# Attention and mixture-of-experts layer on one core: residual rows on GpSimd, and a reordered item loop

## The chip, the cores and the metric

One core of a Trainium2 chip runs the whole kernel. The metric is the device time of one execution in microseconds, as the median of a few runs. One execution was also taken with the profiler.

## The reference

The input is x of 8 sequences, 256 positions and 128 features. Two sublayers follow each other, each as x = x + layernorm(f(layernorm(x))).

```python
# first sublayer: a gated delta rule, 16 heads of 8, scanned over 256 positions
x = x + _layernorm(_L0_attn_ref(_layernorm(x), ...))
# second sublayer, the one that matters here: 8 experts, the best 2 for each row
normed = _rmsnorm(x, norm_weight)
probs = softmax(normed @ router_weight.T)
topk_w, topk_idx = top_k(probs, 2);  topk_w = topk_w / sum(topk_w)
for e in range(8):
    gate, up = split(normed @ gate_up_weight[e].T)          # 352 each
    out_e = (silu(gate) * up) @ down_weight[e].T
    moe_out = moe_out + combine[..., e, None] * out_e
return x + clip(residual_alpha, -0.5, 2.0) * moe_out
```

The inputs are 2048 rows of 128, so 4096 pairs of a row and an expert.

## The kernel before, in words

The attention sublayer takes the first 185 us or so and is not touched. Then the router picks two experts a row on DVE, TensorE sorts the 4096 pairs by expert with products of one-hot matrices, and DVE turns that into lists: `src` (which row stands at each place), `dest` (where each result goes), `item_ei` (the expert of an item) and `item_ti` (its tile). The sorted rows form NP = 32 tiles of 128 rows. A tile that spans several experts is worked on once for each, so there are NT = 39 items. All of this is written out by hand: every engine has its own program, and semaphores order them.

For an item j the engines do this:

- GpSimd gathers each tile's rows with one indirect DMA (L1051) into one of RG = 8 buffers `xg`, and scatters each finished tile with another (L1059). Scatter i stands behind gather i + 16 (`LEAD`) in its program and waits for result i + 7 (`y_kept`). Gather j waits until tile j - 8 has been turned. After gather 31 only scatters are left.
- TensorE turns tile j + 1 (`turn`, L1702), forms item j's gate and up products (`gate_up`, L1717: six products, each as two passes) and then the down product of item j - 1 (`down`, L1727). The number of the item's tile is read from memory into a register (`tile_of_item`, L1705) ahead of the gate products and behind the previous down product. Items 3 to 26 run in a loop of eight items an iteration; the rest are written out.
- ScalarE copies the expert's weights into one of two buffers each, `gu_cur` (L787, 128x704) and `down_cur` (L791, 128x384), and takes the gate through Silu (`gate`, L799). The copy for the down product of item j + 1 waits for a down product to end. It runs in a loop of two items an iteration.
- DVE moves the turned row into `xgT` (`rows`, L1441), multiplies gate by up (`hide`, L1447) and merges the down product into its tile of `y_all` (`result`, L1458). Its program is written out.

Besides this DVE has other work between the items. At the start come the limits by which `result` keeps only an item's own rows (L1424 to L1434). In each of items 1 to 4 it writes four of the 16 residual rows `h_all` (L1474), (x - mean)/std of the row block. After item 4's share it works out the router's weights in nine small instructions (L1477 to L1485), each waiting for the one before, and from item 5 on it writes one of 32 diagonals (L1495) an item, which hold these weights.

After the last scatter has landed, SyncE reads the rows back, and TensorE adds the residual rows and the weighted results (L1762 to L1772). ScalarE and DVE then apply the last layernorm, and the output leaves.

Of the kernel before, what the change touches and what calls it, by code (L numbers as in the profile page):

```python
# [47 lines left out]
XR = 16  # L48
WARM_UP = 5
# [118 lines left out]
def build(nc, x, Wq, bq, Wk, bk, Wv, bv, q_conv, k_conv, v_conv, Wa, ba, Wb, bb, Wg, bg,  # L168
          gn_scale, gn_bias, Wo, bo, norm_w, router_t, gu_t, down_t, res_alpha, conv_rows, head_mask, batch_mask, out):
    ctx = ExitStack()  # L170
    with ctx:
# [162 lines left out]
        gu_cur = states_flat[:, 2 * P:2 * P + 2 * GU].rearrange("p (k n) -> p k n", k=2)  # L334
        down_cur = wx[:, :, :].rearrange("p t d -> p (t d)")[:, 0:6 * P].rearrange("p (k j n) -> p k j n", k=2, j=3)
# [178 lines left out]
        def _(act):  # L514
# [270 lines left out]
            def copy_gu(j, k, e):  # L785

                nc.scalar.copy(gu_cur[:, k, :], gu_w[:, bass.ds(e, 1), :].rearrange("p a n -> p (a n)")  # L787
                               ).then_inc(gu_cur_ready, 1)

            def copy_down(j, k, e):  # L790
                nc.scalar.copy(down_cur[:, k].rearrange("p j n -> p (j n)"),  # L791
                               down_w[:, bass.ds(e, 1)].rearrange("p a j n -> p (a j n)")).then_inc(down_cur_ready, 1)
# [12 lines left out]
            e0, e1 = expert(0), expert(1)  # L805
            copy_gu(0, 0, e0)
            copy_gu(1, 1, e1)
            copy_down(0, 0, e0)
            gate(0, 0, True)
            copy_gu(2, 0, expert(2))  # L810
            copy_down(1, 1, e1)
            for j in (1, 2):
                e_gu, e_down = expert(j + 2), expert(j + 1)
                gate(j, j % 2, j == 1)
                copy_gu(j + 2, j % 2, e_gu)
                act.wait_ge(down_psum, j)
                copy_down(j + 1, (j + 1) % 2, e_down)
            with act.Fori(0, (NT - 5) // 2) as it:
                for k in (1, 0):
                    j = it * 2 + (4 - k)  # L820
                    e_gu, e_down = expert(j + 2), expert(j + 1)
                    gate(j, k)
                    copy_gu(j + 2, k, e_gu)
                    act.wait_ge(down_psum, j)
                    copy_down(j + 1, 1 - k, e_down)
            e_last = expert(NT - 1)
            gate(NT - 2, 1)
            act.wait_ge(down_psum, NT - 2)
            copy_down(NT - 1, 0, e_last)
            gate(NT - 1, 0)  # L830
# [17 lines left out]
        def _(pool):  # L848
# [198 lines left out]
            for j in range(NP + LEAD):  # L1047
                if j < NP:
                    if j >= RG:
# [3 lines left out]
                                          ).then_inc(xg_in[j % RG], 16)  # L1053
                i = j - LEAD
# [761 lines left out]
```

## Time and profile before

| | |
|---|---|
| median of 3 runs | 331.51 us (330.56 to 331.74) |
| profiled execution, its own time | 331.65 us |
| its span, first to last instruction | 329.8 us |
| mean granted clock of TensorE | 0.912 of full speed |
| busy: TensorE, DVE, ACT, GpSimd | 269.6, 249.8, 196.6, 226.6 us |
| the items' stage | about 217 to 310 us |

Busy times and shares are of the span; the 1.85 us between the span and the execution's own time lie around it. In the profile PE is TensorE, PEld its weight loads, ACT ScalarE, POOL GpSimd and SP SyncE; a q behind a name is that engine's sequencer. Start times count from the first instruction.

### The profile page before, as it was taken

To read this page: it belongs to the slowest core of one execution; us is meant where nothing else is said; L and a number is where in the kernel's file an instruction comes from. 1 tells how busy PE (TensorE), PEld (TensorE's weight loads), DVE (VectorE), ACT (ScalarE), POOL (GpSimd) and SP (SyncE) were. 2 spreads that over 40 slices of the span, in tenths; PEclk is the share of its full clock that TensorE was granted. 3 is DMA by queue.
4 is the path that set the end of the run, shared out by engine and by line. 5 is a ranking of instruction groups with operands and counts; after the bars stand their busy time and mean duration, and the time that the engine had idled before them with its cause. 6 is when DMAs were issued, how large, how long until landed. Compare 5 with 4: busy or idle time off the path is not lost.

```text
span 329.8 us, 5850 instructions
## 1 busy us (share of the span) xinstructions
PE 269.6 (82%) x1447; PEld 196.0 (59%) x1448; DVE 249.8 (76%) x696; ACT 196.6 (60%) x568; POOL 226.6 (69%) x328
## 2 busy tenths in 40 slices
PE   7999689949865089998998891469699999999883
PEld 5344244435633066556676570458699999999663
DVE  4653969999999999999999598878645556654215
ACT  1467769682443424665565499856366667777324
POOL 2535549999999999999996295477427777754400
PEclk9999799999959569997979876599989999999998
DMA  7442434411000150010114550311101111111084
GB/s 187 89 140 83 130 116 123 143 52 45 0 1 0 44 131 19 18 31 1 34 34 94 140 245 25 104 48 50 40 11 57 48 56 49 48 50 34 33 256 129
DMA packets 34539, 24.20 MB, mean 73 GB/s; under 512 B 12688, under 2 KB 32144, under 8 KB 34384
## 3 DMA queue, kind: packets, MB, share of 16 engines
q1 hardware_dynamic: 31296, 19.43, 20.4%
q0 software_dynamic: 2144, 4.46, 4.4%
q8 instruction: 10, 0.16, 0.2%
q10 hardware_dynamic: 1072, 0.01, 0.2%
q14 instruction: 17, 0.14, 0.1%
HBM read 15.24 MB, written 8.65 MB: 72 GB/s over the span
## 4 chain that ended last, share of the span: by engine, by line
DVE 34%; PE 29%; issue 6%; ACT 6%; DMA 3%; DVEq 1%; POOL 0%; POOLq 0%; ACTq 0%; SPq 0%
PE banks L1717 16%; DVE banks L1272 8%; DVE banks L1254 7%; PE banks L1727 7%; DVE outer L1263 4%; DVE ring L1240 4%; PE banks L1772 2%; PE banks L1673 2%; ACT qs L766 2%; DVE banks L1218 2%; DVE ring L1213 1%; ACT xn L757 1%; DVE ring L1184 1%; DMA gateT<-expert_rows 1%; DVE banks L1190 1%
## 5 line engine op out<-in xcount | busy, mean ns | idle before, releaser
L1645 PE MATMUL banks<-slots_buf,ident 128*128 128x256 f32 (+3 forms) x236 | 58.8, 397 | 16.0 <-POOL slots_buf L119 15.7
L1717 PE MATMUL banks<-slots_buf,states 128*128 (+2 forms) x468 | 60.5, 280 | 3.1 <-DVE slots_buf L1441 1.4
L1645 PEld LDWEIGHTS banks<-slots_buf,ident 128*128 128x128 f32 x236 | 40.1, 206 | 35.2 <-issue 14.9
L1717 PEld LDWEIGHTS banks<-slots_buf,states 128*128 128x128 f32 (+1 forms) x468 | 54.9, 185 | 5.4 <-issue 4.3
L1447 DVE TENSOR_TENSOR slots_buf<-slots_buf,banks 128x384 f32<-128x384 f32 x39 | 21.6, 554 | 34.5 <-ACT slots_buf L799 33.8
L1575 PE MATMUL banks<-front 128*128 128x512 f32 x96 | 44.5, 614 | 3.9 <-ACT qs L628 3.2
L1059 POOL DMA_INDIRECT expert_rows<-ring,dest x32 | 31.4, 981 | 23.0 <-DVE ring L1458 18.2
L1051 POOL DMA_INDIRECT us<-expert_inputs,src x32 | 31.1, 971 | 16.3 <-issue 8.5
L119 POOL TENSOR_TENSOR slots_buf<-states,qn 128x256 f32<-128x256 f32 x59 | 37.7, 678 | 1.4 <-DVE us L1254 1.3
L1727 PE MATMUL banks<-wx,slots_buf 128*128 128x128 f32 (+1 forms) x234 | 33.4, 279 | 2.8 <-issue 2.8
L799 ACT ACTIVATE slots_buf<-banks 128x384 f32<-128x384 f32 x39 | 19.2, 491 | 27.3 <-PE banks L1717 27.3
L705 ACT ACTIVATE outer<-banks,gc 128x64 f32<-128x64 f32 x30 | 11.3, 377 | 39.7 <-DVE ring L1240 39.7
L1575 PEld LDWEIGHTS banks<-front 128*128 128x128 f32 x96 | 18.1, 195 | 27.6 <-issue 25.9
L1727 PEld LDWEIGHTS banks<-wx,slots_buf 128*128 128x128 f32 (+1 forms) x234 | 29.8, 195 | 3.4 <-issue 3.1
L787 ACT COPY states<-raw 128x704 f32 x39 | 30.0, 770 | 3.0 <-DVE item_ti L1409 2.8
L1272 DVE TENSOR_REDUCE banks<-outer 128x32 f32<-128x288 f32 (+1 forms) x62 | 25.5, 461 | 0.1
L1254 DVE TENSOR_REDUCE banks<-ring 128x32 f32<-128x288 f32 x60 | 24.7, 462 | 0.2 <-DVE ring L1240 0.2
L1263 DVE TENSOR_TENSOR outer<-raw,banks 128x256 f32<-128x256 f32 x62 | 23.3, 422 | 0.1
L1240 DVE TENSOR_TENSOR ring<-wx,banks 128x256 f32<-128x256 f32 x62 | 23.3, 423 | 0.0
L1538 PE MATMUL banks<-slots_buf,ident 128*128 128x448 f32 (+1 forms) x64 | 18.2, 446 | 5.5 <-POOL slots_buf L967 3.1
L791 ACT COPY wx<-front 128x384 f32 x39 | 20.0, 512 | 2.5 <-PE banks L1727 2.3
L135 POOL TENSOR_TENSOR slots_buf<-us,aq_low 128x96 f32<-128x96 f32 (+6 forms) x52 | 19.5, 415 | 0.0
(274 smaller groups left out, 559.2 us busy)
## 6 DMA issues: line engine op xcount, KB each, us to landing
qkv_scratch<-qs SPq DMA_DIRECT2D x12, 256.0 KB, 2.3
raw<-qkv_scratch SPq DMA_DIRECT2D x6, 512.0 KB, 3.2
raw<-_ffn_gate_up_weight_dram SPq DMA_DIRECT2D x1, 2816.0 KB, 10.2
x_all<-in_L_attn_x_dram SPq DMA_DIRECT2D x4, 256.0 KB, 4.7
front<-n_L_ffn_down_weight_dram SPq DMA_DIRECT2D x2, 512.0 KB, 5.0
o_scratch<-qs SPq DMA_DIRECT2D x8, 128.0 KB, 1.8
slots_buf<-o_scratch SPq DMA_DIRECT2D x8, 128.0 KB, 2.5
expert_inputs<-qs SPq DMA_DIRECT2D x4, 256.0 KB, 2.3
```

Source lines behind the costliest of these rows:

```text
L119: eng.tensor_tensor(slots[:, s].rearrange("p (c r) d -> p c r d", r=C), states[:, c0:c1, s * D:(s + 1) * D].unsqueeze(2).broadcast_to([P, ...
L787: nc.scalar.copy(gu_cur[:, k, :], gu_w[:, bass.ds(e, 1), :].rearrange("p a n -> p (a n)")).then_inc(gu_cur_ready, 1)
L1051: gp.indirect_dma_start(out=xg[:, j % RG, :], out_offset=None, in_=nm_d, in_offset=bass.IndirectOffsetOnAxis(ap=src[:, j:j + 1], axis=0)). ...
L1059: gp.indirect_dma_start(out=y_d, out_offset=bass.IndirectOffsetOnAxis(ap=dest[:, i:i + 1], axis=0), in_=y_all[:, i, :], in_offset=None).th ...
L1240: v.tensor_tensor(ws[:, c % (2 * RING), :, rows, 0:D], wx[:, tok, :].unsqueeze(2).broadcast_to([P, C, DL, D]), state_psum(c).rearrange("p ...
L1254: v.tensor_reduce(dst, ws[:, c % (2 * RING), :, rows, :], AX.X, ALU.add).then_inc(scan, 1)
L1263: v.tensor_tensor(outer[:, c % 2, a * DL * D:(a + 1) * DL * D, 0:C].rearrange("p (d e) i -> p d e i", d=DL), kd[c // CH][:, c % CH].unsque ...
L1272: v.tensor_reduce(state_psum(c + 1)[:, half], outer[:, c % 2, half, 0:C + (c > 0)], AX.X, ALU.add).then_inc(scan, 1)
L1575: ins = mm(banks[:, bank_of(g, w), :], w_tap[:, w, k, :], x_pad[:, b0:b0 + TG, k + h * SH:k + (h + 1) * SH], start=(k == 0), stop=(k == KW ...
L1645: mm(output_rows(n, s), ident[:, :], slot_rows(slots, s, first_row(s)), start=(s == 0), stop=(not last_block and s == SLOTS - 1)).then_inc ...
L1717: ins = mm(banks[0:m, bank, q * P:(q + 1) * P], gu_cur[:, k, at + h0:at + h0 + m], rhs, start=True, stop=True)
L1727: ins = mm(banks[:, 5 + k, 0:P], hidden[0:m, k, q * P:(q + 1) * P], down_cur[0:m, k, q, :], start=(q == 0), stop=(q == 2))
```

## The change

The 16 residual rows are written by GpSimd, one after each of gathers 4 to 19. The nine instructions of the weights are spread over items 1 to 5, and the diagonals start one item later. TensorE turns tile j + 1 between the gate half and the up half of item j, and reads the next item's tile number behind item j's products, ahead of the down product. `gu_cur` and `down_cur` have three buffers each, so that ScalarE copies gate and up weights three items ahead and the down copy waits for nothing of its own. The loops of TensorE and ScalarE are written out. The reciprocal of std is taken earlier on DVE.

```diff
+KC = 3
+H_AT = 4
-        gu_cur = states_flat[:, 2 * P:2 * P + 2 * GU].rearrange("p (k n) -> p k n", k=2)
-        down_cur = ...[:, 0:6 * P].rearrange("p (k j n) -> p k j n", k=2, j=3)
+        gu_cur = states_flat[:, 0:KC * GU].rearrange("p (k n) -> p k n", k=KC)
+        down_cur = ...[:, 0:3 * KC * P].rearrange("p (k j n) -> p k j n", k=KC, j=3)
 # ScalarE
-            with act.Fori(0, (NT - 5) // 2) as it:
-                for k in (1, 0):
-                    j = it * 2 + (4 - k)
-                    e_gu, e_down = expert(j + 2), expert(j + 1)
-                    gate(j, k)
-                    copy_gu(j + 2, k, e_gu)
-                    act.wait_ge(down_psum, j)
-                    copy_down(j + 1, 1 - k, e_down)
+            for j in range(NT):
+                if j + KC < NT:
+                    of_item[j + KC] = expert(j + KC)
+                gate(j, j % 2, j < 2)
+                if j + 1 < NT:
+                    copy_down(j + 1, of_item.pop(j + 1))
+                if j + KC < NT:
+                    copy_gu(j + KC, of_item[j + KC])
 # GpSimd, behind gather j
+                i = j - H_AT
+                if 0 <= i < T:
+                    if i == 0:
+                        pool.wait_ge(std_h_ready, 2)
+                    gp.tensor_scalar(h_all[:, i, :], x_all[:, i, :], x_neg[:, i:i + 1], std_h[:, i:i + 1],
+                                     ALU.add, ALU.mult).then_inc(h_ready, 1)
 # DVE
+            dve.wait_ge(std_h_ready, 1)
+            v.reciprocal(std_h[:, :], std_h[:, :]).then_inc(std_h_ready, 1)
-                if j == 1:
-                    dve.wait_ge(std_h_ready, 1)
-                    own.link(v.reciprocal(std_h[:, :], std_h[:, :]))
-                for i in range((j - 1) * TG, j * TG):
-                    v.tensor_scalar(h_all[:, i, :], ...).then_inc(h_ready, 1)
-            dve.wait_ge(exp_done, 2)
-            own.link(v.tensor_reduce(r_s[:, 5, :], r_p[:, :, :], AX.X, ALU.add))
...
+                if j == 1:
+                    dve.wait_ge(exp_done, 2)
+                    own.link(v.tensor_reduce(r_s[:, 5, :], r_p[:, :, :], AX.X, ALU.add))
+                    own.step(v.reciprocal(r_s[:, 5, :], r_s[:, 5, :]))
+                if j == 2:
+                    own.wait()
+                    own.link(v.tensor_tensor(r_s[:, 3, :], r_s[:, 3, :], r_s[:, 5, :], ALU.mult))
+                    own.step(v.tensor_tensor(r_s[:, 4, :], r_s[:, 5, :], r_s[:, 3, :], ALU.add))
...
+                c = j - 6
 # TensorE
+            turn(0)
+            t = 0
+            for j in range(NT):
+                gate_up(j, t)
+                if j + 1 < NT:
+                    t = tile_of_item(j + 1)
+                if j:
+                    down(j - 1)
+            down(NT - 1)
 # and in gate_up, behind the three gate products
+                    if at == 0 and j + 1 < NP:
+                        turn(j + 1)
```

## Rows read from the trace of the kernel before

**Rows 1.** Busy us (and instructions) by stretch, then TensorE's granted clock, DMA share, GB/s

```profile
219.20:234.00 14.80, 13.12 (x108) 12.04 (x108) 12.37 (x44) 9.88 (x20) 11.31 (x12) 1.00 0.19 54
234.00:240.60 6.60, 4.49 (x26) 4.28 (x27) 3.39 (x12) 2.26 (x4) 1.01 (x2) 0.79 0.07 20
...
250.20:291.70 41.50, 41.02 (x363) 40.27 (x362) 24.71 (x77) 29.88 (x58) 31.75 (x33) 1.00 0.17 52
```

**Rows 2.** Order of time, TensorE in item 12; then item 38 to the last result

```profile
250.09 0.27 PE L1702 MATMUL banks<-ident,us 128*128 128x128 f32 x1
250.21 1.49 PE L1717 MATMUL banks<-slots_buf,states 128*128 x12
...
252.20 0.27 PE L1702 MATMUL banks<-ident,us 128*128 128x128 f32 x1
...
306.07 1.49 PE L1717 MATMUL banks<-slots_buf,states 128*128 x12
...
309.83 0.35 DVE L1458 SCALAR_TENSOR_TENSOR ring<-banks,limit,ring 128x128 f32 x1 [0.89 <-PE banks L1727]
```

**Rows 3.** Order of time around the weights' arithmetic, DVE and TensorE

```profile
232.17 0.28 DVE L1477 TENSOR_REDUCE r_s<-r_p 128x16 f32<-128x128 f32 x1
232.49 0.25 DVE L1478 RECIPROCAL r_s<-r_s 128x16 f32<-128x16 f32 x1
...
235.03 0.56 DVE L1447 TENSOR_TENSOR slots_buf<-slots_buf,banks 128x384 f32<-128x384 f32 x1 [0.68 <-DVE weight L1485]
...
237.13 2.26 PE L1717 MATMUL banks<-slots_buf,states 128*128 x12 [0.42 <-DVE slots_buf L1447]
```

**Rows 4.** TensorE's sequencer loading item 13's tile number, and the products that need it

```profile
L1705 PEldq TENSOR_LOAD <-item_ti x1: 427/427/427, 251.2 to 251.2; - x1
...
252.35 1.59 PE L1717 MATMUL banks<-slots_buf,states 128*128 x12
```

**Rows 5.** Order of time, the first three items

```profile
217.45 1.57 PE L1717 MATMUL banks<-slots_buf,states 128*128 128x128 f32 x12 [0.54 <-DVE slots_buf L1441]
...
219.58 0.55 DVE L1447 TENSOR_TENSOR slots_buf<-slots_buf,banks 128x384 f32<-128x384 f32 x1
...
221.23 0.34 DVE L1441 TENSOR_SCALAR slots_buf<-banks,normw_sb 128x128 f32<-128x128 f32 x1
...
222.45 1.49 PE L1717 MATMUL banks<-slots_buf,states 128*128 x12
```

**Rows 6.** Order of time, gathers 0, 4, 15, 17 and 31, the last scatter, and what they need

```profile
212.89 0.18 DVE L1398 TENSOR_SCALAR src<-src_f 128x32 int32<-128x32 f32 x1
...
213.90 1.12 POOL L1051 DMA_INDIRECT us<-expert_inputs,src  x1 [4.27 <-DVE src L1398]
...
216.62 0.30 PE L1702 MATMUL banks<-ident,us 128*128 128x128 f32 x1 [1.16 <-DMA us<-expert_inputs,src]
...
219.33 0.94 POOL L1051 DMA_INDIRECT us<-expert_inputs,src  x1 [0.31 <-issue]
...
233.12 0.95 POOL L1051 DMA_INDIRECT us<-expert_inputs,src  x1 [0.30 <-issue]
...
245.95 0.97 POOL L1051 DMA_INDIRECT us<-expert_inputs,src  x1 [0.31 <-issue]
...
281.96 0.97 POOL L1051 DMA_INDIRECT us<-expert_inputs,src  x1 [0.30 <-issue]
...
310.49 0.97 POOL L1059 DMA_INDIRECT expert_rows<-ring,dest  x1 [0.30 <-DVE ring L1458]
```

**Rows 7.** Rows of 128x128 on GpSimd (ns min/median/max) and DVE; a plain DMA on GpSimd

```profile
L1014 POOL TENSOR_SCALAR wx<-slots_buf,gn_ab x6: 443/538/622, 187.9 to 192.6; 128x128 f32<-128x128 f32 x6
...
L1474 DVE TENSOR_SCALAR kn<-x_all,x_neg,std_h 128x128 f32<-128x128 f32 x16 | 4.4, 359 | 0.0
...
59.01 0.79 POOL L971 DMA_DIRECT2D ab_bh<-ab_scratch  x1
```

More of the change, by code:

```diff
@@ L333, in build @@
         xgT = slots_buf[:, o1 + 6 * P:o1 + (6 + XR) * P].rearrange("p (k n) -> p k n", k=XR)
[L334 to L335 removed]
+        gu_cur = states_flat[:, 0:KC * GU].rearrange("p (k n) -> p k n", k=KC)
+        down_cur = wx[:, :, :].rearrange("p t d -> p (t d)")[:, 0:3 * KC * P].rearrange("p (k j n) -> p k j n", k=KC, j=3)
         y_all = ring[:, 0:NP * P].rearrange("p (t n) -> p t n", t=NP)
@@ L1465, in _ @@
             rows(2)
[L1466 to L1488 removed]
+            t = tile_of_item(0)
+            for j in range(1, NT):
                 hide(j, j % 2)
@@ L1492, in _ @@
                     rows(j + 2)
-                c = j - 5
-                if c < FT:
+                if j == 1:
[6 more added lines that the diff above has]
+                    own.step(v.tensor_tensor(r_s[:, 4, :], r_s[:, 5, :], r_s[:, 3, :], ALU.add))
+                if j == 3:
+                    own.wait()
+                    own.step(v.reciprocal(r_s[:, 4, :], r_s[:, 4, :]))
+                    own.step(v.tensor_scalar(alpha_sb[:, :], alpha_sb[:, :], -0.5, 2.0, ALU.max, ALU.min))
+                if j == 4:
+                    own.wait()
+                    own.step(v.tensor_scalar(r_s[:, 4, :], r_s[:, 4, :], alpha_sb[:, 0:1], None, ALU.mult))
+                if j == 5:
+                    own.wait()
+                    for k, probability in ((0, 5), (1, 3)):
+                        own.step(v.tensor_tensor(weight[:, :, k], r_s[:, probability, :], r_s[:, 4, :], ALU.mult))
+                c = j - 6
+                if c == 0:
+                    own.wait()
+                if 0 <= c < FT:
                     v.tensor_scalar(diag[:, c, :], ident[:, :], weight[:, c // 2, c % 2:c % 2 + 1], None,
@@ L1695, in _, with turn @@
             ins.then_inc(rows_psum, 1)
-            def turn(t, k, slot, loads, first=False):
-                pe.wait_ge(xg_in[slot], loads)
-                if not first:
+            def turn(t):
+                pe.wait_ge(xg_in[t % RG], 16 * (t // RG + 1))
+                if t >= 2:
                     pe.wait_ge(xgT_ready, t - 1)
-                nc.tensor.transpose(banks[:, 7 * k, 0:P], xg[:, slot, :], ident[:, :]).then_inc(xgT_psum, 1)
+                nc.tensor.transpose(banks[:, 7 * (t % 2), 0:P], xg[:, t % RG, :], ident[:, :]).then_inc(xgT_psum, 1)
@@ L1704, in tile_of_item, with gate_up @@
             def tile_of_item(j):
-                return pe.value_load(item_ti[0:1, bass.ds(j, 1)], min_val=0, max_val=NP - 1)
-            def gate_up(j, k, turned, first=False, early=False):
-                t = 0 if first else tile_of_item(j)
+                return pe.value_load(item_ti[0:1, j:j + 1], min_val=0, max_val=NP - 1)
+            def gate_up(j, t):
+                k = j % 2
                 pe.wait_ge(gu_cur_ready, j + 1)
-                pe.wait_ge(xgT_ready, turned)
-                if not first and not early:
+                pe.wait_ge(xgT_ready, min(j + 1, NP))
+                if j >= 2:
```

82 lines of the change are left out of this document (17 added, 65 removed).

## The prediction

> **What bounds the kernel now.** I read four views: busy time by stretches, to find the stage that the edit touches and who is full there; the order of time inside that stage, to see what one item costs and where the pattern breaks; the loads of item numbers on TensorE's queue; and GpSimd's order of time, since it gets new work. An item is one expert applied to one tile of 128 rows; there are 39, and 32 tiles.
>
> From 250.2 to 291.7 us TensorE is busy 41.02 of 41.5 us at a granted clock of 1.00 (the 2.4 GHz level), while DVE is busy 24.7, ACT 29.9 and GpSimd 31.8 [rows 1]. So TensorE bounds the late items. Before that it does not: from 234.0 to 240.6 it is busy 4.49 of 6.6 us. One undisturbed item with a row turn lasts from 250.09 (a turn, its gate and up products, a down product) to 252.20 (the next turn) [rows 2], 2.11 us; the turn's own share is the step from 250.09 to 250.21, 0.11 with the rounding that fits the pace, so an item without a turn takes 2.00. Call S(j) the start of item j's gate and up products. The rows give S(0) = 217.45, S(2) = 222.45, S(12) = 250.21 and S(38) = 306.07; the last result is written at 310.18 (309.83 + 0.35), 4.11 us after S(38), and the last scatter starts at 310.49 [rows 2, 5, 6]. What follows (scatter landing, read back, sum, output) waits for that scatter and is not changed; I carry any shift of it to the end one for one.
>
> **What the items lose now.** From S(2) to S(12) the ten items take 27.76 us and ten undisturbed ones 21.1: 6.66 lost. From S(12) to S(38) they take 55.86; 19 with a turn and 7 without need 40.09 + 14.0 = 54.09: 1.77 lost.
>
> **The weights' arithmetic** (DVE, once, after item 4's share). From 232.17 to 235.03 DVE works through nine small dependent instructions and a load, and only then the multiplication of the hidden rows for item 5 at 235.03; TensorE's next gate products start at 237.13, and with the clock that fell in the wait (mean 0.79 in the stretch, so partly the 1.2 GHz level, with 2.1 of 6.6 us idle there) they take 2.26 us instead of 1.49 [rows 1, 2, 3]. This is the largest piece of the 6.66. Spread over five items, the same instructions come in twos and threes, at most 0.28 + 0.25 us and a load. Cover: where items are undisturbed DVE is busy 24.71 of 41.50 us, so 1.26 of each 2.11 [rows 1], and 0.85 us is open for these 0.53 and a load. If the cover failed, a late hidden row hurts only through the down product, which is 1 us away. I price it at nothing.
>
> **The 16 residual rows leave DVE**, 0.36 us each [rows 7], four after each of items 1 to 4: 1.4 us on top of 1.26 in items of 2.11, which is why items 1 to 4 run late. On DVE the gain is the rest of the 6.66. The reciprocal ahead of them moves into a wait of DVE for TensorE and costs nothing.
>
> **Item numbers loaded earlier, no loops, three buffers.** The load of item 13's number starts at 251.2 and its products at 252.35, though the turn before it ended its slot at 252.2 [rows 4]: a load that starts less than 1.15 us ahead shows. In the old order it stands behind a down product's wait for DVE; in the new one ahead of that wait, so some 1.8 us ahead of need. Together with the loop edges and the copies of ScalarE (third buffer: no copy waits for a product just ended) I take the whole 1.77 as recovered. ScalarE's work is unchanged, busy 29.88 of 41.50 us, 1.52 of each 2.11 [rows 1], with a load hidden under a copy.
>
> **The first items.** S(0) waits for the first tile's turn and row, and stays at 217.45. The new order turns tile 1 in the middle of item 0's products and needs no turn between, so S(1) is about 219.3. Then DVE's limits stand in the way: hidden row of item 0 at 219.58 to the end of the row of tile 2 at 221.23 + 0.34 is 1.99 us [rows 5]; the gate of item 0 ends some 0.5 us after S(1), at 219.8, and the hidden row follows, so that row ends at 221.85 and S(2) is 222.0, 0.45 earlier than now.
>
> **Sum if TensorE bounds.** 0.45 + 6.66 + 1.77 = 8.9 us. S(38) = 222.0 + 29 x 2.11 + 7 x 2.00 = 297.2, last result 301.3, last scatter 301.6.
>
> **What GpSimd pays.** Each of steps 4 to 19 gets a row of 128x128 between its DMAs. Such a row on GpSimd takes 0.443 to 0.622 us, 0.54 in the mean [rows 7]. Now gathers go at (233.12 - 219.33)/11 = 1.25 us, and gather plus scatter at (281.96 - 245.95)/14 = 2.57 [rows 6]. Let c be what a row adds. Gather 4 starts at 219.33; gather 31 then starts at 219.33 + 12 x 1.25 + 4 x 2.57 + 11 x 2.57 + 16c = 272.9 + 16c, because the faster items no longer let GpSimd wait (scatter 0 needs result 7, due at 237.5). A gather has landed 2.72 us after its start (213.90 to the turn at 216.62) [rows 6], and turn 31 is due in the middle of item 30, at S(30) + 0.78 = 281.9. So c up to 0.39 costs nothing, and beyond that each 0.1 us costs 1.6 us. The last scatter can start 2.57 + 15 x (2.57 - 1.25) = 22.4 us after gather 31, which keeps 301.6 up to the same c. All rests on c. Half the answer is the 0.30 us between two indirect DMAs. If it passes while the row runs, c = 0.54 - 0.30 = 0.24; if it stays, c = 0.54. The nearest row is the plain DMA of GpSimd at 59.01: it starts at the end of the instruction before it with no idle time [rows 7]. Indirect DMAs are another kind, so this is no proof; I take 0.24. The bounds are 0.14 (0.44, gap hidden) and 0.92 (0.62 and a second gap).
>
> Beside it, a rule: the Trainium skill, Perfetto Trace Analysis, section Optimizing Scalar/DVE Operations, says that GpSimd and DVE share an SBUF port, so moving work between the two might not help. The trace agrees as far as it shows: one and the same GpSimd instruction takes between 0.44 and 0.62 us while DVE works beside it [rows 7]. By that rule c would lie at the upper end, and the gain be some 5 us, as in the third case.
>
> **The cases.**
> 1. TensorE bounds, c up to 0.39: 331.65 - 8.9 = 322.75 on the profiled execution; that one lies 0.14 over the median of the runs, 331.51, so 322.6; I write 322.8, as some stall of 0.2 will be left. Chance 0.45; its own range 322.0 to 324.2. Against it: a row may cost all its 0.54.
> 2. The gap stays, c = 0.54: gather 31 starts at 281.5 and has landed at 284.2, 2.4 late. 325.0. Chance 0.27. For it: the gap is 0.30 at every indirect DMA, after a wait too.
> 3. Rows lengthened by DVE's port use, gap kept: c = 0.62 to 0.75, 3.7 to 5.8 late: 326.3 to 328.4. Chance 0.15. For it: the upper figure of the GpSimd rows; against it: most of DVE's work in the items reads PSUM and one SBUF operand.
> 4. Slower: an indirect DMA that follows a compute instruction starts anew. The first gather comes after compute: it starts at 213.90, 0.83 us after its indices were written (212.89 + 0.18), and takes 1.12; later ones start 0.3 after their release and take 0.94 [rows 6]. If each row brought this, c = 0.54 + 0.53 + 0.18 = 1.25, gather 31 would be 13.8 us later than TensorE needs it, and the time 322.6 + 13.8 = 336.4. It decides from c = 0.95 on (0.39 + 8.9/16); slower by over 0.5% from 1.05. Against it: a first DMA may simply be slow once. Chance 0.06.
> 5. The spreading does not free TensorE (another wait, DVE's loads for instance, takes the place at each item, 0.1 to 0.25 us over 39 items): half the gain goes, 326 to 331. Chance 0.07, half of it within 0.5%.
>
> A change of under 0.5% (1.66 us) can hardly be told from none here. The range 321.8 to 328.2 holds cases 1, 2, nearly all of 3 and some of 5. Faster 0.90, same 0.04, slower 0.06.
>
> **What would show it.** Right: items at 2.11 us from item 2 on, no stretch of clock below 1.00 after 222, S(38) near 297, last scatter near 301.6, GpSimd rows with no 0.30 gap on one side. Case 2 or 3: from some item after 25 each turn waits for a gather, items at 2.57 until item 30. Case 4: gathers in steps of 2.4 us from 219 on. What would make it wrong altogether: a wait of DVE or ScalarE at every item that the old trace hides behind the stalls.

## The result and the profile after

Each kernel was run four times, in turn on one chip. The kernel before took 331.17 us (330.56 to 331.74), the changed one 323.05 us (322.75 to 324.46). The ratio is 0.9764, with a 95% interval of 0.9728 to 0.9799, so 7.8 to 8.1 us were gained. The profiled execution of the changed kernel took 323.25 us with a span of 321.4 us, and its mean granted clock was 0.915.

Below I use one measure that is less noisy than the total. The *stage* is the time from the first gate products, S(0), to the start of the last scatter, in the profiled execution. It was 310.49 - 217.45 = 93.04 us before [rows 5, 6] and is 302.04 - 217.47 = 84.57 us now: 8.47 less.

First the same stretches as in [rows 1], of the changed kernel. The columns are busy us and instructions of TensorE, its weight loads, DVE, ScalarE and GpSimd, then the granted clock, the DMA share and GB/s.

```profile
219.20:234.00 14.80, 14.01 (x123) 13.83 (x124) 10.16 (x34) 10.86 (x21) 12.75 (x19) 1.00 0.14 42
234.00:240.60 6.60, 6.60 (x62) 6.60 (x61) 4.39 (x14) 4.81 (x10) 5.75 (x9) 1.00 0.16 47
250.20:282.00 31.80, 31.80 (x289) 31.80 (x288) 21.04 (x61) 23.70 (x47) 24.18 (x26) 1.00 0.17 53
```

TensorE is now busy in all of the 6.6 us in which it had been idle for 2.1, at a clock of 1.00 instead of 0.79. In the late items it was nearly full before and is full now. DVE is still busy only about two thirds of the time there (21.04 of 31.80), GpSimd three quarters (24.18).

The order of time on TensorE, items 2, 6, 7 and 38:

```profile
222.36 0.92 PE L1717 MATMUL banks<-slots_buf,states 128*128 x6 [0.76 <-issue]
...
230.90 0.83 PE L1717 MATMUL banks<-slots_buf,states 128*128 x6
231.56 0.27 PE L1702 MATMUL banks<-ident,us 128*128 128x128 f32 x1
231.67 0.83 PE L1717 MATMUL banks<-slots_buf,states 128*128 x6
232.33 0.83 PE L1731 MATMUL banks<-wx,slots_buf 128*128 128x128 f32 x6
233.00 0.83 PE L1717 MATMUL banks<-slots_buf,states 128*128 x6
...
297.62 1.49 PE L1717 MATMUL banks<-slots_buf,states 128*128 x12
```

A gate half, a turn, an up half, a down product, and 2.11 us later the next gate half (230.90 to 233.00): the pace of the undisturbed item in [rows 2]. The gates from item 3 (224.57) to item 31 (283.62) stand 2.11 us apart, and those after it 2.00, to S(38) = 297.62. The one idle time that is left between items is the 0.76 us ahead of item 2.

GpSimd, in order of time: gathers 4 and 5 with the first residual row (L1050), then gather 31 and the last scatter; below them, from the view of one source line, all 16 residual rows (ns min/median/max, first and last start).

```profile
219.34 0.94 POOL L1043 DMA_INDIRECT us<-expert_inputs,src  x1 [0.30 <-issue]
220.33 0.46 POOL L1050 TENSOR_SCALAR kn<-x_all,x_neg,std_h 128x128 f32<-128x128 f32 x1
220.95 0.97 POOL L1043 DMA_INDIRECT us<-expert_inputs,src  x1 [0.17 <-issue]
...
279.04 0.96 POOL L1043 DMA_INDIRECT us<-expert_inputs,src  x1 [0.31 <-issue]
...
302.04 0.97 POOL L1057 DMA_INDIRECT expert_rows<-ring,dest  x1 [0.30 <-DVE ring L1458]
```

```profile
L1050 POOL TENSOR_SCALAR kn<-x_all,x_neg,std_h x16: 444/449/478, 220.3 to 248.8; 128x128 f32<-128x128 f32 x16
```

A row takes 0.45 us and starts 0.05 us after the end of the gather. The idle time ahead of the next gather is 0.17 us instead of 0.30: part of the gap passes under the row, not all of it. A step with a gather now lasts 1.62 us in the mean (the first goes from 219.34 to 220.95) instead of 1.25, so a row costs 0.37 us. Gather 31 starts at 279.04. The trace has its landing 2.44 us later, at 281.48, and the turn that needs it comes at 282.18, when TensorE is ready for it. In e1 below, turns that wait for their gather start 0.04 us after it has landed, so some 0.65 us are to spare here.

### The profile page after: what moved, and what is told of

It reads as the page before. It is cut to its first block, busy times and chain, and to the rows that moved or that the text cites. A ratio compares the mean times of both kernels' runs of the same rounds, so it can differ in the third digit from the quotient of the medians.

```text
span 321.4 us, 5567 instructions
## 1 busy us (share of the span) xinstructions
PE 268.7 (84%) x1447; PEld 197.2 (61%) x1447; DVE 249.2 (78%) x680; ACT 195.9 (61%) x567; POOL 234.4 (73%) x344
## 4 chain that ended last, share of the span: by engine, by line
DVE 31%; PE 30%; issue 6%; ACT 5%; DMA 4%; POOL 3%; DVEq 0%; POOLq 0%; ACTq 0%; SPq 0%
PE banks L1717 16%; PE banks L1731 8%; DVE banks L1270 8%; DVE banks L1252 7%; DVE outer L1261 4%; DVE ring L1238 4%; PE banks L1763 2%; ACT qs L768 2%; DVE banks L1216 2%; DVE ring L1211 2%; ACT xn L759 1%; DVE ring L1182 1%; DMA gateT<-expert_rows 1%; DVE banks L1188 1%; PE banks L1702 1%
## 5 line engine op out<-in xcount | busy, mean ns | idle before, releaser
L1645 PE MATMUL banks<-slots_buf,ident 128*128 128x256 f32 (+3 forms) x236 | 58.0, 393 | 15.7 <-POOL slots_buf L121 15.5
L1717 PE MATMUL banks<-slots_buf,states 128*128 (+2 forms) x468 | 61.9, 275 | 1.4 <-issue 0.8
L1645 PEld LDWEIGHTS banks<-slots_buf,ident 128*128 128x128 f32 x236 | 39.2, 202 | 35.0 <-issue 13.4
L1717 PEld LDWEIGHTS banks<-slots_buf,states 128*128 128x128 f32 (+1 forms) x468 | 55.7, 182 | 1.9 <-issue 1.2
L1575 PE MATMUL banks<-front 128*128 128x512 f32 x96 | 43.0, 596 | 3.9 <-ACT qs L630 3.2
L1575 PEld LDWEIGHTS banks<-front 128*128 128x128 f32 x96 | 17.4, 188 | 26.7 <-issue 25.0
L1731 PE MATMUL banks<-wx,slots_buf 128*128 128x128 f32 (+1 forms) x234 | 32.6, 275 | 0.5 <-issue 0.5
L1538 PE MATMUL banks<-slots_buf,ident 128*128 128x448 f32 (+1 forms) x64 | 20.7, 488 | 1.9 <-ACT rn L544 1.9
```

Of the source, the lines that this page charges most:

```text
L1575: ins = mm(banks[:, bank_of(g, w), :], w_tap[:, w, k, :], x_pad[:, b0:b0 + TG, k + h * SH:k + (h + 1) * SH], start=(k == 0), stop=(k == KW ...
L1645: mm(output_rows(n, s), ident[:, :], slot_rows(slots, s, first_row(s)), start=(s == 0), stop=(not last_block and s == SLOTS - 1)).then_inc ...
L1717: ins = mm(banks[0:m, bank, q * P:(q + 1) * P], gu_cur[:, j % KC, at + h0:at + h0 + m], rhs, start=True, stop=True)
L1731: ins = mm(banks[:, 5 + k, 0:P], hidden[0:m, k, q * P:(q + 1) * P], down_cur[0:m, j % KC, q, :], start=(q == 0), stop=(q == 2))
```

## The experiments

The total of each kernel is set against that of the kernel before, measured beside it on the same chip. The stage is of its profiled execution, one for each kernel. In the first three groups each kernel is the changed one with one thing put back or added, and its stage is set against 84.57 us; in the loops' group it is the kernel before with one thing changed, against 93.04 us.

| kernel | total, us | ratio to before (95%) | stage, us | difference, us |
|---|---|---|---|---|
| u1, weights in one block | 325.89 | 0.9834 (0.9774 to 0.9894) | 85.95 | +1.38 |
| u2, residual rows on DVE | 324.12 | 0.9805 (0.9759 to 0.9852) | 85.70 | +1.13 |
| u12, both | 327.38 | 0.9842 (0.9758 to 0.9926) | 88.03 | +3.46 |
| u3, late load | 323.21 | 0.9763 (0.9712 to 0.9813) | 84.58 | +0.01 |
| u35, turn first, late load | 324.08 | 0.9773 (0.9706 to 0.9840) | 84.95 | +0.38 |
| u345, and two buffers | 325.47 | 0.9806 (0.9738 to 0.9875) | 85.19 | +0.62 |
| e1, each residual row twice | 329.26 | 0.9972 (0.9944 to 1.0001) | 90.79 | +6.22 |
| a1, before without loops | 328.85 | 0.9883 (0.9776 to 0.9990) | 89.52 | -3.52 |
| a2, only TensorE's loop out | 327.81 | 0.9888 (0.9840 to 0.9937) | 88.62 | -4.42 |
| a3, only ScalarE's loop out | 330.03 | 0.9956 (0.9926 to 0.9987) | 91.29 | -1.75 |
| b1, tile 2's row ahead of the limits | 323.12 | 0.9751 (0.9714 to 0.9788) | 84.40 | -0.17 |
| b2, and four residual rows on DVE | 322.61 | 0.9749 (0.9705 to 0.9792) | 84.19 | -0.38 |

The kernel before had medians of 330.64 (u1, u2, u3, e1), 331.45 (u12, u35, u345, a1) and 331.56 us (the rest).

Of the ratios only those of e1, a2 and a3 lie wholly above the interval of the changed kernel (0.9728 to 0.9799). What is said of the others rests on the stage, and so on one profile of each. One part of the totals' noise stands in the profiles: S(0) lies between 216.48 us (b2) and 219.68 us (u345), and the stage leaves that out. What the stage does not leave out is the clock, where it falls.

### DVE's two parts: u1, u2 and u12

u1 puts the nine instructions of the weights back into one chain behind item 4's share.

```diff
-                if j == 1:
-                    dve.wait_ge(exp_done, 2)
...
+                if j == 4:
+                    dve.wait_ge(exp_done, 2)
+                    own.link(v.tensor_reduce(r_s[:, 5, :], r_p[:, :, :], AX.X, ALU.add))
+                    own.link(v.reciprocal(r_s[:, 5, :], r_s[:, 5, :]))
...
```

> The changed kernel with the nine instructions of the weights again in one chain, behind item 4's share of DVE. My theory: this chain was the largest stall of the kernel before (3.05 us at TensorE plus 1.4 by the clock that fell with it), so 2 to 4.4 us come back, 325 to 327.5 us, with a gap of TensorE near item 6 and a stretch of clock below 1.00. Rival: the order on TensorE (load, turn) carries the gain and the chain is hidden now: 323 to 323.5 us.

The stage is 1.38 us longer, less than the 2 to 4.4 us of the theory, though the total of 325.89 us lies in its range. All but 0.1 us is one stall of TensorE, ahead of the down product of item 5, whose hidden row DVE writes only behind the chain. In order of time, of u1:

```profile
234.26 0.55 DVE L1447 TENSOR_TENSOR slots_buf<-slots_buf,banks 128x384 f32<-128x384 f32 x1 [0.68 <-DVE weight L1482]
...
234.92 0.91 PE L1724 MATMUL banks<-wx,slots_buf 128*128 128x128 f32 x6 [1.03 <-ACT wx L794]
```

DVE waits 0.68 us behind the chain, exactly as in [rows 3], but TensorE is idle for 1.03 us only. The trace names ScalarE's copy as the releaser, but what came last was DVE's hidden row: it ends at 234.81, and the product starts 0.11 us later. The next gate half, at 235.66, takes 0.91 us and not 1.49: the clock did not fall.

u2 puts the 16 residual rows back on DVE, four in each of items 1 to 4, and takes them from GpSimd.

```diff
-                    gp.tensor_scalar(h_all[:, i, :], x_all[:, i, :], ...).then_inc(h_ready, 1)
...
+                if 1 <= j < 5:
...
+                    for i in range((j - 1) * TG, j * TG):
+                        v.tensor_scalar(h_all[:, i, :], x_all[:, i, :], ...).then_inc(h_ready, 1)
```

> The changed kernel with the 16 residual rows back on DVE, four in each of items 1 to 4, beside the spread weights. My theory: DVE then has some 3 us of work in items of 2.11, TensorE waits in items 2 to 6, 1 to 4 us come back: 324.2 to 327 us; GpSimd's gathers run at 1.25 us apart and nothing later waits for them. Rival: with the weights spread, DVE has room for the rows as well: 323.0 us, no change.

The stage is 1.13 us longer, at the low end of the theory. In order of time, the down product of item 3 on TensorE, and DVE ahead of it:

```profile
228.51 0.91 PE L1731 MATMUL banks<-wx,slots_buf 128*128 128x128 f32 x6 [0.51 <-issue]
```

```profile
225.91 1.24 DVE L1470 TENSOR_SCALAR kn<-x_all,x_neg,std_h 128x128 f32<-128x128 f32 x4
226.94 0.21 DVE L1478 TENSOR_TENSOR r_s<-r_s 128x16 f32<-128x16 f32 x1
...
227.86 0.55 DVE L1441 TENSOR_TENSOR slots_buf<-slots_buf,banks 128x384 f32<-128x384 f32 x1 [0.47 <-issue]
```

Four residual rows take 1.24 us in a run on DVE, the weights' pieces another 0.4, and the hidden row comes late by the half microsecond that the down product waits. The step from S(4) to S(5) is 0.89 us too long and the one before it 0.41 (a stall of 0.17 us and slower products behind it), while S(3) comes 0.33 us sooner. From item 6 on the pace is 2.11.

u12 does both.

> The changed kernel with both parts of DVE undone: the weights in one chain behind item 4, and the residual rows back on DVE in items 1 to 4. Alone, the chain cost 1.4 us between the first gate products and the last scatter, and the rows 1.1. Theory A, they add up to more than their sum, because each uses up the 0.85 us an item that hides the other: 4 to 6.6 us over the changed kernel in that stretch, a gap of some 3 us of TensorE and a fallen clock behind it, some 328 us. Theory B, they are additive: 2.5 us, 325.6 us.

Together they cost 3.46 us, which is neither theory's number; 1.38 + 1.13 would be 2.51. Of u12, the down product of item 5 and the gate half of item 7, and the stretch of 236 to 240 us with its clock (the column ahead of the last two):

```profile
235.27 1.20 PE L1724 MATMUL banks<-wx,slots_buf 128*128 128x128 f32 x6 [1.92 <-ACT wx L794]
236.26 1.49 PE L1710 MATMUL banks<-slots_buf,states 128*128 x6
```

```profile
236.00:240.00 4.00, 4.00 (x25) 4.00 (x24) 1.24 (x5) 0.72 (x2) 0.94 (x1) 0.61 0.03 8
```

The stall has grown from 1.03 to 1.92 us. DVE writes the last four residual rows from 230.89 to 232.00 and only then begins the chain, 0.16 us behind S(6), where u1 began it 0.87 us ahead of S(6). Behind the longer stall the granted clock is 0.61 in the stretch, so that half of an item takes 1.49 us instead of 0.83. In each of the two parts alone that did not happen. Against the changed kernel, S(7) is 2.07 us late and S(8) 3.46 us: 1.39 us come with the slow products alone. Without them the two together would cost 0.4 us less than their sum. So what goes beyond the sum is the clock, seen in one profile; the totals (0.9834 for u1, 0.9842 for u12) do not part the two kernels. What one part costs does hang on the other all the same: the residual rows cost 1.13 us alone, while in u12 S(6) is 0.34 us earlier than in the changed kernel, and they cost something only through the chain.

### TensorE's order and the buffers: u3, u35 and u345

u3 reads the number of the tile inside the gate products' function again, behind the previous down product.

```diff
-            def gate_up(j, t):
+            def gate_up(j):
                 k = j % 2
+                t = tile_of_item(j) if j else 0
...
-                if j + 1 < NT:
-                    t = tile_of_item(j + 1)
```

> The changed kernel with each tile number read ahead of its own gate products, behind the down product's waits, as before; still no loops. My theory: the load shows whenever it starts less than 1.15 us ahead; 1 to 2 us come back, 324 to 325 us, in steps of 0.1 to 0.3 at single items. Rival: it was the loop edges alone, and the place of the load is worth nothing: 323.0 us.

The stage is the same to 0.01 us, as the rival had it. The sequencer of u3 loading the numbers of items 11 and 12, and the first half of item 11's products:

```profile
L1705 PEldq TENSOR_LOAD <-item_ti x2: 300/304/309, 241.2 to 243.3; - x2
```

```profile
242.59 0.83 PE L1718 MATMUL banks<-slots_buf,states 128*128 x6
```

Even in the late place a load starts 1.4 us ahead of its products (241.2 to 242.59). TensorE's sequencer runs that far ahead of its engine. In [rows 4] it was 1.15 us.

u35 also puts the turn back ahead of the gate half, so that the order is turn, load, gate and up products.

```diff
                 k = j % 2
+                if j + 1 < NP:
+                    turn(j + 1)
+                t = tile_of_item(j) if j else 0
...
-                    if at == 0 and j + 1 < NP:
-                        turn(j + 1)
```

> The changed kernel with TensorE's order as before (turn, then load, then gate and up products), still no loops and three buffers. The late load alone cost nothing. Theory A: the turn between the down product and the load is what made the load late; 1 to 1.8 us come back over the items after the sixth, in steps of 0.1 to 0.3. Theory B: the loops or the copies carried the 1.77 us, and this costs nothing: 84.6 us from the first gate products to the last scatter.

The stage is 0.38 us longer, and the pace is 2.11 up to item 28 here too. The last two steps with a turn are longer. On TensorE in order of time, then the two loads of the items' numbers:

```profile
277.57 1.49 PE L1720 MATMUL banks<-slots_buf,states 128*128 x12
...
279.94 1.59 PE L1720 MATMUL banks<-slots_buf,states 128*128 x12
...
282.48 0.71 PE L1720 MATMUL banks<-slots_buf,states 128*128 x4 [0.17 <-issue]
```

```profile
L1705 PEldq TENSOR_LOAD <-item_ti x2: 297/300/303, 279.0 to 281.5; - x2
```

They are 2.37 and 2.54 us, where 2.11 is the pace. Gathers 30 and 31 start at 276.44 and 279.00 and have landed at 278.92 and 281.48. The turns themselves come 0.6 us after that, at 279.57 and 282.04, and do not wait. But in the sequencer's order the load stands behind the turn's wait for its gather: the two loads start at 278.95 and 281.52, 0.04 us after the landings, and the products 0.99 and 0.96 us after the loads, at 279.94 and 282.48. In items 4 to 28 the loads start 1.2 to 1.4 us ahead and nothing shows. So the late turn is worth 0.4 us in this kernel, by keeping the load free of the gather, and only because GpSimd is that close.

u345 adds the two buffers and the old order of ScalarE's copies, the wait for a down product included. The loops stay written out.

```diff
-KC = 3
+KC = 2
...
-                if j + 1 < NT:
-                    copy_down(j + 1, of_item.pop(j + 1))
                 if j + KC < NT:
                     copy_gu(j + KC, of_item[j + KC])
+                if j + 1 < NT:
+                    if j:
+                        act.wait_ge(down_psum, j)
+                    copy_down(j + 1, of_item.pop(j + 1))
```

> As the one before (turn, then load, then products), and with two weight buffers and ScalarE's old order of copies and waits; still no loops on any engine. Theory A (order and copies): at least 1 us over the changed kernel from the first gate products to the last scatter. Theory B (the loops alone cost the 1.77 us): nothing, 84.6 us in that stretch.

It is 0.62 us longer than the changed kernel in its stage. One step, from item 27 to item 28, stands out: 2.97 us from 277.13, which is 0.86 too long. TensorE, the load of item 28's number, then gather 29 on GpSimd and, for this one gather, the time from its start to its landing:

```profile
277.13 1.49 PE L1720 MATMUL banks<-slots_buf,states 128*128 x12
...
280.10 1.59 PE L1720 MATMUL banks<-slots_buf,states 128*128 x12 [0.70 <-ACT states L789]
```

```profile
L1705 PEldq TENSOR_LOAD <-item_ti x1: 310/310/310, 279.0 to 279.0; - x1
```

```profile
275.51 0.96 POOL L1043 DMA_INDIRECT us<-expert_inputs,src  x1 [0.31 <-PE banks L1702]
```

```profile
DMA to landing us min/median/max: 3.5/3.5/3.5
```

The releaser named is ScalarE's copy of the weights at 279.05, but that copy is for item 29; item 28's had ended at 277.71. What came last was gather 29. It took 3.49 us to land, until 279.00, where the gathers around it took 2.5. The sequencer waited for it at the turn of tile 29, and so loaded item 28's number at 279.04, and the products followed 1.06 us later. It is the chain of u35 with one slow gather in it. So neither the 0.86 us nor the 0.62 us is a price of two buffers: no item of this run shows the third buffer to be worth anything.

### GpSimd's spare time: e1

e1 has GpSimd write each residual row twice, the first time into memory that nobody reads. The result of the layer is the same.

```diff
...
+                    gp.tensor_scalar(spare, x_all[:, i, :], x_neg[:, i:i + 1], std_h[:, i:i + 1],
+                                     ALU.add, ALU.mult)
                     gp.tensor_scalar(h_all[:, i, :], x_all[:, i, :], ...).then_inc(h_ready, 1)
```

> The changed kernel in which GpSimd writes each residual row twice, the second time into unused memory (work added, nothing left out). My theory: the row adds 0.37 us a step now and leaves gather 31 only 0.4 us early; 16 more rows of 0.45 us push it 7.2 us, so TensorE waits at turns from about item 12 to 30, 6.8 us in all: 329.9 us. Rival: GpSimd is off the path and the gathers have more room than that: 323 to 324 us.

In order of time on GpSimd, a pair of rows and the next gather, and gather 31; on TensorE, the turns of tiles 29 and 30; and from the view of waits over the items, what TensorE waited for (us in total, times, longest):

```profile
221.29 0.45 POOL L1054 TENSOR_SCALAR slots_buf<-x_all,x_neg,std_h 128x128 f32<-128x128 f32 x1
221.74 0.45 POOL L1056 TENSOR_SCALAR kn<-x_all,x_neg,std_h 128x128 f32<-128x128 f32 x1
222.35 0.97 POOL L1044 DMA_INDIRECT us<-expert_inputs,src  x1 [0.16 <-issue]
...
286.82 0.97 POOL L1044 DMA_INDIRECT us<-expert_inputs,src  x1 [0.30 <-issue]
```

```profile
284.15 0.33 PE L1708 MATMUL banks<-ident,us 128*128 128x128 f32 x1 [0.16 <-DMA us<-expert_inputs,src]
...
286.80 0.33 PE L1708 MATMUL banks<-ident,us 128*128 128x128 f32 x1 [0.31 <-DMA us<-expert_inputs,src]
```

```profile
PE banks L1708 <- DMA us<-expert_inputs,src: 3.3, 10, 1.2
```

Gather 31 starts 286.82 - 218.41 = 68.41 us after S(0); in the changed kernel this is 61.57. So the second rows put it off by 6.84 us, and 6.22 us of that come out in the stage. What did not come out is the spare time, 6.84 - 6.22 = 0.62 us, as read above from the landing of gather 31 (0.65). The waiting turns start 0.04 us after their gathers have landed (tile 30: landed at 286.76, turned at 286.80). This is the picture that the prediction gave for its second and third case: turns some 2.5 us apart, each waiting for its gather. In the total most of the gain is gone: 1.4 us of 8 are left. The theory came close: 329.26 us, where it gave 329.9.

### The loops: a1, a2 and a3

These start from the kernel before. a1 writes out both loops and changes nothing else; a2 does so for TensorE's alone, a3 for ScalarE's alone.

```diff
-            with act.Fori(0, (NT - 5) // 2) as it:
+            for it in range((NT - 5) // 2):
...
-            with pe.Fori(0, (NP - 4) // RG) as it:
+            for it in range((NP - 4) // RG):
```

> The kernel before with the loops of TensorE and ScalarE written out and nothing else changed. Theory A (order and copies): under 0.5 us saved. Theory B (loops): 1.5 to 2 us saved, all in items 8 to 27, none in items 27 to 38, which were written out already: 91.2 us from the first gate products to the last scatter instead of 93.0.

The stage is 3.52 us shorter, more than either theory gave. The median is 2.6 us lower, or 3.2 us without the one execution of the four that took 387.41 us. S(12) is at 248.63. From S(0) to S(12) a1 takes 31.10 us, the kernel before 250.21 - 217.45 = 32.76. From S(12) to the last scatter a1 takes 307.05 - 248.63 = 58.42 us, the kernel before 60.28, and the changed kernel 302.04 - 243.56 = 58.48 (its S(12) is 224.57 + 9 x 2.11). So without loops the kernel before runs its late items just as fast as the changed one, and the loops had also cost 1.66 us ahead of item 12. Of these, 0.79 us lie between S(10) and S(12) (5.01 us before, 4.22 in a1), where TensorE's loop goes round. Of the kernel before, the branch and the load behind it in TensorE's sequencer, and the products of item 11:

```profile
L1745 PEldq COMPARE_BRANCH  x1: 244/244/244, 246.1 to 246.1; - x1
```

```profile
L1705 PEldq TENSOR_LOAD <-item_ti x1: 300/300/300, 246.8 to 246.8; - x1
```

```profile
248.00 1.59 PE L1717 MATMUL banks<-slots_buf,states 128*128 x12 [0.53 <-ACT states L787]
```

From the branch on the sequencer is in its own instructions, one behind the other: the branch, the load 0.7 us after it, and the products 1.16 us after the load. ScalarE's copy is named as the releaser, but none of the sequencer's waits there lasts longer than 0.05 us.

What stays in a1 is DVE's stall. In order of time on TensorE, and the stretch of 236 to 240:

```profile
235.25 0.91 PE L1727 MATMUL banks<-wx,slots_buf 128*128 128x128 f32 x6 [2.07 <-issue]
...
236.34 2.33 PE L1717 MATMUL banks<-slots_buf,states 128*128 x12
```

```profile
236.00:240.00 4.00, 3.92 (x23) 3.68 (x22) 1.65 (x5) 1.67 (x3) 0.94 (x1) 0.63 0.06 16
```

> The kernel before with only TensorE's loop written out; ScalarE keeps its own. Both written out saved 3.5 us between the first gate products and the last scatter (93.0 to 89.5). Theory A: TensorE's edges at items 11 and 19, 0.7 us each, and the slower start of its loop are the larger half: 2 us saved, and the small steps at odd items stay, as they come from ScalarE's edges of two items. Theory B: ScalarE's edges delay the gate, the hidden row and then the load, and are nearly all of it: under 1 us saved here.

```profile
235.77 0.91 PE L1727 MATMUL banks<-wx,slots_buf 128*128 128x128 f32 x6 [2.31 <-issue]
...
236.94 1.59 PE L1717 MATMUL banks<-slots_buf,states 128*128 x12 [0.16 <-DVE slots_buf L1447]
```

```profile
236.00:240.00 4.00, 3.84 (x34) 3.61 (x34) 2.45 (x9) 1.86 (x4) 0.94 (x1) 1.00 0.06 16
```

These are the same places of a2. It is 4.42 us shorter than the kernel before, more than a1. But in its profiled execution the clock stays at 1.00 behind a stall of 2.31 us, longer than that of a1, while it falls to 0.63 there. In a1 the steps behind the stall, from 236.34 to 239.96 and 242.30, are together 1.7 us over the pace. By that, TensorE's loop itself is worth about 4.4 - 1.7 = 2.7 us, and the rest is a fall of the clock that did not come. The medians, which lie within 1.1 us of each other, don't part a2 from a1. Theory A, 2 us for TensorE's loop, is the nearer one.

> The kernel before with only ScalarE's loop written out; TensorE keeps its own. Theory A: some 1.5 us saved, the steps of 0.1 to 0.26 at odd items gone, the two of 0.7 us at items 11 and 19 left. Theory B: 2.5 us or more saved.

The stage is 1.75 us shorter, near theory A. Of a3, the same stretch:

```profile
236.00:240.00 4.00, 3.58 (x20) 3.35 (x20) 1.60 (x6) 0.51 (x1) 0.94 (x1) 0.61 0.06 16
```

The clock falls as before. Where TensorE's loop goes round, at items 11 and 19, a step is 0.4 us too long (2.53 and 2.50 us). In order of time of a3, items 10 and 11:

```profile
245.11 1.49 PE L1717 MATMUL banks<-slots_buf,states 128*128 x12
...
247.64 1.04 PE L1717 MATMUL banks<-slots_buf,states 128*128 x7 [0.26 <-issue]
```

In a2 these two are gone, and single steps that are 0.04 to 0.1 us too long stay, seven of them behind item 12; ScalarE's loop has two items an iteration. About 2.7 us for the one and 1.75 us for the other are more than the 3.52 us for both, so they overlap.

### The first items: b1 and b2

b1 is the changed kernel with DVE writing tile 2's row ahead of the second half of the limits.

```diff
             hide(0, 0)
-            high_limits()
             rows(2)
+            high_limits()
```

> The changed kernel with DVE writing the row of tile 2 ahead of the upper limits instead of behind them. The third item's gate products waited for it 0.76 us. My theory: item 2 starts some 0.7 us earlier, and as the gathers had 0.6 us to spare at turn 31, 0.5 to 0.7 us are saved: 322.4 us. Rival: the hidden row of item 1 comes later behind the limits and gives it back: 323.0 us.

S(2) comes 3.96 us after S(0) instead of 4.89, which is 0.93 us sooner, but S(3) only 0.21 us sooner (6.89 and 7.10 us after S(0)). In order of time of b1, DVE and TensorE:

```profile
221.00 0.53 DVE L1431 TENSOR_TENSOR low<-passed,low 128x39 f32<-128x39 f32 x1
...
222.97 0.56 DVE L1447 TENSOR_TENSOR slots_buf<-slots_buf,banks 128x384 f32<-128x384 f32 x1 [0.75 <-issue]
```

```profile
223.67 0.91 PE L1731 MATMUL banks<-wx,slots_buf 128*128 128x128 f32 x6 [0.59 <-DVE slots_buf L1447]
```

The rival was right. The wait has moved from the gate half of item 2 to the down product of item 1, whose hidden row DVE now starts at 222.97 (222.27 in the changed kernel). It had been idle for 0.75 us ahead of it. The total doesn't change. The limit at 221.00 took 0.53 us, where it takes 0.19 to 0.28 us in the other kernels; the last section comes back to this.

b2 adds to b1 that DVE writes the last four residual rows, in items 8, 10, 12 and 14.

```diff
-                if 0 <= i < T:
+                if 0 <= i < T - 4:
...
+                if j in (8, 10, 12, 14):
+                    i = T - 4 + (j - 8) // 2
+                    v.tensor_scalar(h_all[:, i, :], x_all[:, i, :], ...).then_inc(h_ready, 1)
```

> As the one before, and four of the 16 residual rows go back from GpSimd to DVE, one each at items 8, 10, 12 and 14, where DVE has 0.85 us an item free. My theory: gather 31 comes 1.5 us earlier, so the full 0.7 to 0.8 us of the earlier start are kept: 322.3 us, no more than 0.2 us under the one before. Rival: if gathers do not bind there, the same time as the one before; if DVE's rows delay TensorE, 0.3 us more.

Gather 31 starts at 276.21 and has time to spare again, and the pace stays at 2.11. The stage is 0.38 us shorter than the changed kernel's, the median 322.61 us. Its ratio to the kernel before, 0.9749 (0.9705 to 0.9792), can't be told from 0.9764. It is the fastest of all that were run, by less than can be measured.

## Why the prediction was right, and where it was not

The forecast was 322.8 us, and the time is 323.05. The main line holds: TensorE bounds the items, from item 3 on at 2.11 us each. Not each step held: one was wrong in its attribution, and a row on GpSimd was priced too low, within the room that there was.

- **The pace and the sum.** Right. S(38) came at 297.62 (297.2 was given), the last scatter at 302.04 (301.6). The 0.4 us are all there at item 2 already, 222.36 for 222.0. About half of it is DVE's last limit (L1434), which took 0.59 us instead of 0.40, so that the row of tile 2 ended at 222.06 instead of 221.85; the last section says what it ran beside. The rest is the 0.30 us from the end of that row to the products, for which the trace names nothing but issue. The stage shrank by 8.47 us, and 8.9 had been predicted for it.
- **Which part recovers what.** This step failed. The prediction gave the whole 6.66 us lost ahead of item 12 to DVE's two parts, and only 1.77 us to the loops, the load and the buffers. a1 shows that the loops alone cost 3.52 us: 1.86 behind item 12, where the prediction had them, and 1.66 ahead of it. DVE's parts and the new start get the rest. From a1 to u345, which differ in these alone, the stage goes from 89.52 to 85.19 us, 4.33 us. u345 to the changed kernel gives 0.62, which hangs on one slow gather; by u35 the order alone gives 0.38. The sum 3.52 + 4.33 + 0.62 is 8.47 us. About half of the 1.66 us is the round of TensorE's loop at item 11, and the rest lies in items 2 to 7. The 4.33 us have the fallen clock of a1 in them, some 1.7 us. The total was right since all the parts were in the change: a sum of losses says nothing of whose each loss is. The loops were not put back into the changed kernel, so what they would cost there is not shown.
- **The load of the tile number.** The threshold was right and the place was wrong. Where products came late behind their load, they started 0.96 to 1.20 us after it (u35, u345, the two rounds of the loop in the kernel before), close to the 1.15 us given. But it was not the place behind the down product that made a load late: in u3 the load stands there and costs 0.01 us. In a1, in the old order of everything else, most loads start 1.37 us ahead, as in u3. What had used up the sequencer's time in the kernel before was the loop, and in u35 and u345 the turn's wait for a gather.
- **The third buffer** was counted within the 1.77 us. No run shows it to be worth anything: the 0.62 us of u345 go back to a gather that landed late, and in the new order, where turn 29 is due only at 279.9, that would not have shown.
- **The weights' chain.** It was named the largest piece, with its stall and the fallen clock. In the kernel before without loops it is (2.07 us idle, then the clock at 0.63). Put back alone into the changed kernel (u1) it costs 1.38 us and no clock. Spreading it over items at no cost was right: the pace is 2.11 in items 4 and 5.
- **The residual rows on DVE** were priced as the rest of 6.66 us. Alone they cost 1.13 us (u2), and with the chain in place 3.46 - 1.38 = 2.1 us, of which the fallen clock is 1.4.
- **What GpSimd pays.** The step c was mis-sized: 0.37 us a row, not 0.24. The prediction took the gap of 0.30 us as either hidden or not. It is cut to 0.17, so that c = 0.05 (from the DMA to the row) + 0.45 + 0.17 - 0.30 = 0.37 us. In steps with a scatter too it was 0.41. The threshold of 0.39 was near: gather 31 came at 279.04, where 272.9 + 16 x 0.37 is 278.8, and 0.65 us were left, so that it lay at about 0.41. The price beyond it was right too: in e1 a delay of 6.84 us gives 6.22. One term in it was too large. The 2.72 us from a gather to its turn were those of the first gather; gather 31 landed in 2.44 us, and turns follow 0.04 us later. What had looked like 2.4 us of spare time (16 x 0.15) was 0.65. Case 1 came out, but narrowly, and that it did was in part luck: with rows 0.04 us longer, the turns would have begun to wait for gathers, as in case 2.
- **The port rule.** The Trainium skill, Perfetto Trace Analysis, section Optimizing Scalar/DVE Operations, says that GpSimd and DVE share a port to SBUF, so that moving work between them might not help. The rows on GpSimd took 444 to 478 ns and were not lengthened, and the move helped by 1.1 to 2.1 us. So the rule's doubt did not decide here, although DVE and GpSimd do get in each other's way for a moment in the first items (last section).
- **The start anew** (the slower case) did not happen: gathers behind a row take 0.97 us, and start 0.17 us after it.

What stays open is the clock. The stretch behind the stall (236 to 240 us) has a granted clock of 0.73 before, 0.63 in a1, 0.61 in a3 and in u12, at idle times of 2.23, 2.07, 2.22 and 1.92 us. At 2.31 us in a2 it has 1.00. One profile of each can't say what decides it.

## What to carry to other kernels

Before a loss is given to the engine whose work is seen beside it, undo the loops: here, in a kernel where TensorE's sequencer has little time in hand, writing out two loops was worth 3.5 us of a stage of 93, and half of that lay where another engine's work seemed to be the whole cause. Losses that are measured one by one need not add up: one part alone cost 1.4 us, another 1.1, both 3.5, of which 1.4 us were a fall of the clock that neither brought alone. Where a sequencer takes its instructions in order, look at what stands ahead of a load from memory: a wait or a branch there delays the load, and the engine that the profile names as the releaser may have been done long before. When work goes to an engine between its DMAs, work out the spare time at the last transfer that somebody waits for, with the work, half of the gap and that transfer's own landing counted: here it was 0.65 us in 60.

## What the runs showed of the hardware that was not expected

- A small DVE instruction that runs beside an indirect DMA of GpSimd can last until that DMA instruction ends, or nearly so. The last limit (L1434, 128x39) took 0.18 us where none ran beside it (u2, b1). Beside a gather it took 0.40 us before and 0.59 now, and both times it ended with the gather: in the order of time of the changed kernel below, the limit ends at 221.93 and the gather that began at 220.95 at 221.92. In u1 and u3 it was 0.59 us too, again within 0.02 us of a gather's end. In e1, where the gather began 0.04 us after it, it took 0.26 us. Another limit (L1431) took 0.53 us in b1, to within 0.09 us of the end of its gather. Not each is held: in the changed kernel the two limits ahead of L1434 took their 0.20 us beside the same gather, and in a2 one that ran late in a gather did too. What decides it, these traces don't show. The products and rows of DVE that read PSUM took their usual 0.34 to 0.56 us beside gathers.

```profile
221.34 0.59 DVE L1434 TENSOR_SCALAR limit<-limit 128x39 f32<-128x39 f32 x1
```

- A row of 0.45 us between two indirect DMAs on GpSimd hides about half of the 0.30 us that otherwise lie between them (0.17 us are left). Two rows hide no more than one (0.16 us).
- Each time round TensorE's loop cost 0.4 us in a3, shown as issue and as no wait, and 0.65 to 0.7 us in the kernel before, where ScalarE's copy is named. The load of a number from memory into a register took 0.30 us of the sequencer in the median of 38 (427 ns in [rows 4]), and the products that need it never started less than 0.95 us after the load.
- Most gathers have landed 2.4 to 2.7 us after their start, but single ones took 3.0 to 4.3 us (3.5 in u345, 4.0 in the changed kernel, 4.3 in u35). Where a gather is early, as the 4.0 us one was, that costs nothing.
- A stall of 2.31 us was not followed by a lower clock in a2, while stalls of 1.92 and 2.07 us were, in u12 and a1.
